# Attention over four layers: the first two slots reordered over the engines, and the last item's sums split over two engines

**Profile.** How to read it: one execution, slowest core, us unless ns; L and a number is a source line. 1 busy time by engine, 2 the same in 40 slices (tenths; PEclk the granted TensorE clock), 3 DMA queues, 4 the chain that set the end, 5 groups by cost and what they waited for, 6 DMA issues and landing times.

```text
span 3502.7 us, 70154 instructions
## 1 busy us (share of the span) xinstructions
PE 3365.6 (96%) x27438; PEld 1545.0 (44%) x27438; DVE 2354.6 (67%) x4447; ACT 1763.6 (50%) x2228; POOL 2187.3 (62%) x1050
## 2 busy tenths in 40 slices
PE   5999999999997888889999999999999999999998
PEld 2444444444442322234444444444444444444443
DVE  5666666666656788856676666666666666666666
ACT  3444444444455677764444444444444444444444
POOL 5877777767650000028777776777787677767775
PEclk8999999999999999999999999999999999999999
DMA  4000000000000000000000000000000000000000
GB/s 144 10 10 10 1 10 10 9 3 9 6 10 10 9 12 17 17 1 10 10 1 10 10 10 1 10 10 9 3 10 10 1 10 10 10 1 10 3 1 25
DMA packets 50177, 42.09 MB, mean 12 GB/s; under 512 B 4928, under 2 KB 42176, under 8 KB 49856
## 3 DMA queue, kind: packets, MB, share of 16 engines
q1 hardware_dynamic: 49136, 37.08, 3.5%
q10 hardware_dynamic: 720, 0.53, 0.1%
HBM read 32.36 MB, written 2.10 MB: 10 GB/s over the span
## 4 chain that ended last, share of the span: by engine, by line
PE 89%; ACT 3%; DVE 3%; POOL 2%; issue 2%; DMA 0%; ACTq 0%; POOLq 0%; DVEq 0%
PE ps_j L847 39%; PE ps_j L1036 19%; PE ps_st L996 13%; PE ps_sm L930 6%; PE ps_st L981 3%; PE ps_j L1023 3%; ACT pt L1445 2%; PE ps_sm L1010 2%; POOL acc L711 2%; PE ps_j L1056 1%; PE ps_st L930 1%; PE ps_j L939 1%; PE ps_j L1072 0%; PE ps_j L1047 0%; DVE nmg L1856 0%
## 5 line engine op out<-in xcount | busy, mean ns | idle before, releaser
L711 POOL TENSOR_TENSOR acc<-acc,pt 128x1024 f32<-128x1024 f32 x570 | 1365.5, 2396 | 438.8 <-ACT pt L1445 385.1
L1445 ACT ACTIVATE pt<-ps_st 128x1024 f32<-128x1024 f32 x768 | 742.5, 1019 | 447.2 <-PE ps_st L996 435.4
L1036 PE MATMUL ps_j<-pt,v 128*64 128x512 f32 x3040 | 694.2, 598 | 1.4 <-DVE q_l L1771 1.3
L1866 DVE CUSTOM_DVE_ANT_0 ps_sm<-ps_sm,bias_m,nmx 128x512 f32<-128x512 f32 x666 | 480.1, 756 | 274.6 <-PE ps_j L930 227.7
L847 PE MATMUL ps_j<-w_h,ctx_h 128*128 128x128 f16 x3072 | 533.0, 220 | 1.6 <-ACT rinv L1461 1.1
L847 PE MATMUL ps_j<-w_l,ctx_h 128*128 128x128 f16 x3072 | 532.0, 220 | 0.0
L847 PE MATMUL ps_j<-w_h,ctx_l 128*128 128x128 f16 x3072 | 531.9, 220 | 0.0
L1866 DVE CUSTOM_DVE_ANT_0 ps_sm<-ps_sm,bias_m 128x512 f32<-128x512 f32 x486 | 334.4, 706 | 195.6 <-PE ps_j L930 186.4
L732 POOL TENSOR_TENSOR o_un<-o_un,rinv 128x512 f32<-128x512 f32 x111 | 141.6, 1275 | 485.5 <-ACT rinv L1457 294.9
L1036 PEld LDWEIGHTS ps_j<-pt,v 128*64 128x64 f32 x3040 | 201.8, 136 | 407.6 <-issue 369.6
L1903 DVE RECIPROCAL rinv<-rinv 128x256 f32<-128x256 f32 x190 | 331.2, 1745 | 11.2 <-ACT rinv L1461 1.6
(11 more groups left out here) (182 smaller groups left out, 5490.0 us busy)
## 6 DMA issues: line engine op xcount, KB each, us to landing
w_raw<-wk SPq DMA_DIRECT2D x25, 256.0 KB, 2.8
pt<-ctx_t SPq DMA_DIRECT2D x6, 1024.0 KB, 8.1
w_raw<-wv SPq DMA_DIRECT2D x24, 256.0 KB, 3.6
wo_raw<-wo SPq DMA_DIRECT2D x28, 128.0 KB, 2.0
w_raw<-wq SPq DMA_DIRECT2D x24, 128.0 KB, 2.9
k_h<-k_l SPq DMA_DIRECT2D x72, 32.0 KB, 1.9
x<-x_t SPq DMA_DIRECT2D x4, 512.0 KB, 9.2
acc<-ctx_t SPq DMA_DIRECT2D x2, 1024.0 KB, 8.1
```

The lines of the kernel that those rows point to most:

```text
L711: G.tensor_tensor(total, first, pt[:, n % RING, :], ALU.add).then_inc(s_acc, 1)
L1036: last = MM(dst[h * HD:(h + 1) * HD, :], values_of(p)[:, kt, h * HD:(h + 1) * HD], pt[:, (units(p) + kt) % RING, h * TQ:(h + 1) * TQ], sta ...
L1445: A(pt[:, n % RING, :], src.rearrange("p h q -> p (h q)"), ACT.Exp).then_inc(s_exp, 1)
L1866: last = V.tensor_tensor_reduce(out=src, in0=src, in1=bias_m[:, t, half * HALF:(half + 1) * HALF], scale=-1.0, scalar=nmx[:, 0, t, h:h + 1 ...
```

**Old kernel.**

| what | value |
| --- | --- |
| median of 3 runs (lowest to highest) | 3505.33 us (3504.23 to 3508.11) |
| the profiled execution: its own time, its span | 3504.91 us, 3502.7 us |
| busy: TensorE, VectorE, ScalarE, GpSimd | 96%, 67%, 50%, 62% |
| TensorE busy, 0 to 20, 20 to 40, 40 to 60, 60 to 80 us | 2.53, 8.35, 16.73, 14.54 us |
| granted TensorE clock in these four | 1.00, 0.70, 0.79, 0.83 |
| TensorE busy, 120 to 140 us; 3480 to 3503 us | 20.00 of 20; 13.54 of 23 us |

**Reference program.**

```python
def wide_layer(hidden, ctx, mask_A, mask_B, Wq, Wk, Wv, Wo, bo, tokens_A, tokens_B):   # layers 0, 2, 3
    q, k, v = hidden @ Wq, ctx @ Wk, ctx @ Wv            # 16 heads of 64
    logits = einsum("bhqd,bhkd->bhqk", q, k) * 64 ** -0.5
    col_bias = zeros((HW, T))
    col_bias = col_bias.at[:, tokens_A].set((-20.0 * (1 - mask_A))[:, None])
    col_bias = col_bias.at[:, tokens_B].set((-20.0 * (1 - mask_B))[:, None])
    probs = softmax(logits + col_bias)
    return einsum("bhqk,bhkd->bhqd", probs, v).reshape(B, HW, 1024) @ Wo + bo + hidden

def grouped_layer(x, cond, wq, wk, wv, wo, norm_w):      # layer 1
    xn = x * rsqrt(mean(x * x) + 1e-5) * norm_w
    # 16 query heads of 16, 4 key/value heads, softmax(q k / 4) v
    return x + attention(xn @ wq, cond @ wk, cond @ wv) @ wo

# x is (4, 512, 256) fp32, ctx is (4, 1024, 512) fp32; the layers run 0, 1, 2, 3
```

**Change tried.**

- VectorE: the low part of context piece 0 comes ahead of the wait for the small inputs, then the weights' low part, then the five token rows of layer 0, then the low part of piece 1, then the mask's preparation. Before, the token rows stood after the low part of the first K half, in slot -2. VectorE also takes the low part of context piece 3 from GpSimd, in slot -1.
- GpSimd waits for the token rows (`s_ext_k`) before its first work. The high parts of x for batches 0 and 1 go from GpSimd to ScalarE.
- In slots -2 and -1, Q is projected ahead of the second half of K, and in slot -1 V's first half ahead of K's first half. The order of the PSUM banks and of ScalarE's and VectorE's readers follows; pieces of context and bias move with it on ScalarE.
- Last item: the exponential tiles 0 to 3 are added on GpSimd to one accumulator, tiles 4 to 7 on VectorE to the other (three additions each, where VectorE did seven), and the matmul with ones takes both, in four matmuls where there were two.

The hunk on `bank_users`, which repeats TensorE's new order, and the new semaphore `s_end_add_g` are left out here.

```diff
@@ -739,6 +747,16 @@
             def last_slot():
...
                 sums_lo(q)
+                for kt in range(1, 4):
+                    n, total = units(N - 1) + kt, acc[:, (N - 1) % 2, :]
+                    pool.wait_ge(s_exp, n + 1)
+                    if kt == 1:
+                        pool.wait_ge(s_sum, N - 2)
+                        first = pt[:, (n - 1) % RING, :]
+                    else:
+                        pool.wait_ge(s_end_add_g, kt - 1)
+                        first = total
+                    G.tensor_tensor(total, first, pt[:, n % RING, :], ALU.add).then_inc(s_end_add_g, 1)
                 normalize(q)
...
@@ -750,12 +768,10 @@
...
                 if s == -2:
-                    split_x_hi(0, 0)
+                    pool.wait_ge(s_ext_k, 1)
                     split_x_lo(0, 0)
                     context_lo(2)
-                    context_lo(3)
                 elif s == -1:
-                    split_x_hi(0, 1)
                     split_x_lo(0, 1)
...
@@ -1115,20 +1131,29 @@
...
                     sums(s - 1)
-                if far:
+                if s == -1:
+                    project_v(s + 1, 0)
+                elif far:
                     project_k(s + 2, 0)
...
                     rows_of_reciprocals(s - 1)
-                if nxt and has_values(s + 1):
-                    project_v(s + 1, 0)
-                if far:
+                if s < 0:
+                    if s == -1:
+                        project_k(s + 2, 0)
+                    project_q(s + 2, 0)
+                    score_block(2)
                     project_k(s + 2, 1)
-                    if not late_queries(s):
-                        project_q(s + 2, 0)
-                score_block(2)
+                else:
+                    if nxt and has_values(s + 1):
+                        project_v(s + 1, 0)
+                    if far:
+                        project_k(s + 2, 1)
+                        if not late_queries(s):
+                            project_q(s + 2, 0)
+                    score_block(2)
                 if past:
...
@@ -1304,10 +1329,13 @@
...
             def last_sums():
-                pe.wait_ge(s_end_add, ADDS)
-                for h in range(2):
-                    last = MM(end_sum[h * HD:(h + 1) * HD, :], ones[:, 0:HD], acc[:, (N - 1) % 2, h * TQ:(h + 1) * TQ],
-                              start=True, stop=True)
+                pe.wait_ge(s_end_add_g, 3)
+                for i in range(2):
+                    if i:
+                        pe.wait_ge(s_end_add, 3)
+                    for h in range(2):
+                        last = MM(end_sum[h * HD:(h + 1) * HD, :], ones[:, 0:HD],
+                                  acc[:, (N - 1 + i) % 2, h * TQ:(h + 1) * TQ], start=i == 0, stop=i == 1)
                 last.then_inc(s_end_sum, 1)
             def last_slot():
@@ -1433,7 +1461,7 @@
...
                         act.wait_ge(s_end_pv, k + 1)
-                        act.wait_ge(s_end_add, added(k))
+                        act.wait_ge(s_end_add_g, added(k))
                     elif grouped(q):
...
@@ -1527,9 +1555,14 @@
...
                 act.dma_start(dst, a[name]).then_inc(s_early, 16)
+            def split_x_hi(b):
+                act.wait_ge(s_x_in[b], 16)
+                A(of_batch(xh, b), of_batch(x32, b), ACT.Copy).then_inc(s_xs_h, 1)
+
             context_hi(0)
...
             context_hi(1)
+            split_x_hi(0)
             def wide_slot(s):
...
@@ -1556,32 +1589,37 @@
...
                 if s == -1:
+                    split_x_hi(1)
                     bias(2, 3)
+                    values(s + 1, 0)
+                    context(4)
+                    bias(4, 5)
                 if far:
                     keys_hi(s + 2, 0)
+                if s < 0:
+                    queries_hi(s + 2)
                 if s == -2:
...
                 elif s == -1:
+                    bias(6, 7)
                     context(5)
-                    bias(4, 5)
                 if now:
...
                     sums_out(s - 1)
-                if nxt and has_values(s + 1):
+                if s >= 0 and nxt and has_values(s + 1):
                     values(s + 1, 0)
...
                     output_hi(s - 1)
-                if far:
+                if s >= 0 and far:
                     if not late_queries(s):
...
                 elif s == -1:
-                    bias(6, 7)
                     context(6, 7)
...
@@ -1607,7 +1645,6 @@
...
                     bias(0, 1)
-                    context(4)
                 if now and s % B == 0:
...
@@ -1924,19 +1961,21 @@
...
             V.memset(ones_h[:], 1.0)
+            context_lo(0)
             dve.wait_ge(s_early, 16 * N_EARLY)
...
             link(V.tensor_tensor(tok_f[:], tok_f[:], tok_w, ALU.add))
+            weights_lo(0)
+            for step in range(5):
+                token_rows(0, step)
+            context_lo(1)
             link(V.tensor_scalar(mask_t, mask_t, -1.0, 1.0, ALU.mult, ALU.add))
...
             V.tensor_tensor(bias_q[:], mask_t, sq[:, 1, :], ALU.subtract).then_inc(s_init, 1)
-            context_lo(0)
-            weights_lo(0)
-            context_lo(1)
             def wide_slot(s):
...
@@ -1961,22 +2000,26 @@
...
                 peak()
-                if far:
+                if s != -1 and far:
                     keys_lo(s + 2, 0)
-                if s == -2:
-                    dve.wait_ge(s_init, 1)
-                    for step in range(5):
-                        token_rows(0, step)
                 peak()
...
                     reciprocal(s - 1, 1)
-                if far:
+                if s < 0:
+                    if s == -1:
+                        dve.wait_ge(s_ctx_l[1], 1)
+                        context_lo(3)
+                        keys_lo(s + 2, 0)
+                    queries_lo(s + 2)
+                elif far:
                     keys_lo(s + 2, 1)
                 peak()
-                if far and not late_queries(s):
+                if s >= 0 and far and not late_queries(s):
                     queries_lo(s + 2)
                 peak()
+                if s < 0:
+                    keys_lo(s + 2, 1)
                 if past:
...
@@ -2103,25 +2146,22 @@
             def last_add(kt):
                 p = N - 1
-                n, total = units(p) + kt, acc[:, p % 2, :]
+                n, total = units(p) + kt, acc[:, (p - 1) % 2, :]
                 dve.wait_ge(s_exp, n + 1)
-                if kt == 1:
-                    dve.wait_ge(s_sum, p - 1)
+                if kt == 5:
+                    dve.wait_ge(s_sum, p)
                     first = pt[:, (n - 1) % RING, :]
                 else:
-                    dve.wait_ge(s_end_add, kt - 1)
+                    dve.wait_ge(s_end_add, kt - 5)
                     first = total
...
             def last_slot():
                 p = N - 1
-                last_add(1)
                 second_half(p - 1)
-                last_add(2)
-                last_add(3)
                 reciprocal(p - 1, 0)
                 reciprocal(p - 1, 1)
-                for kt in range(4, 8):
+                for kt in range(5, 8):
                     last_add(kt)
...
```

More of the change, by code:

```diff
@@ L270, in bank_users @@
                     then("sum" if grouped(s - 1) else "pvb", s - 1)
-                if far:
+                if s == -1:
+                    then("v0", s + 1)
+                elif far:
                     then("k0", s + 2)
-            if s == -1:
-                then("bias", 4)
-                then("bias", 5)
+            if s < 0:
+                if s == -1:
+                    then("bias", 4)
+                    then("bias", 5)
+                    then("k0", s + 2)
+                then("q0", s + 2)
+                if s == -1:
+                    then("bias", 6)
+                    then("bias", 7)
+                then("k1", s + 2)
             if past:
                 then("rb" if grouped(s - 1) else "sum", s - 1)
-            if nxt and has_values(s + 1):
-                then("v0", s + 1)
-            if far:
-                then("k1", s + 2)
-                if not late_queries(s):
[L283 to L286, removed]
+            if s >= 0:
+                if nxt and has_values(s + 1):
+                    then("v0", s + 1)
+                if far:
+                    then("k1", s + 2)
+                    if not late_queries(s):
+                        then("q0", s + 2)
             if past:
@@ L501, in build @@
         s_done = sem("s_done")
+        s_end_add_g = sem("s_end_add_g")
         s_end_add = sem("s_end_add")
@@ L1124, in wide_slot @@
                     rows_of_reciprocals(s - 1)
-                if nxt and has_values(s + 1):
-                    project_v(s + 1, 0)
-                if far:
-                    project_k(s + 2, 1)
-                    if not late_queries(s):
-                        project_q(s + 2, 0)
-                score_block(2)
```

(14 more changed lines are left out.)

**Predicted.** TensorE is gapless after about 120 us, so only the first two slots, set by the token rows' end, and the end can gain: 9 + 1 + 1.4, 11.4 us off 3505.3, gives 3493.9, range 3489 to 3499.5.

**Effect.** The edit hardly moved the run time (-0.22%).

| | before | after |
| --- | --- | --- |
| median of 16 runs each (lowest to highest) | 3505.27 us (3504.23 to 3508.24) | 3497.92 us (3496.56 to 3499.08) |
| ratio, 95% interval | | 0.9978 (0.9970 to 0.9986) |
| the profiled execution: its time, its span | 3504.91, 3502.7 us | 3498.58, 3496.4 us |

The change takes 7.4 us off, 0.22%, by the medians, and 6.3 us by the two profiled executions. The forecast was 3493.9 us, 11.4 us less than before, with a range from 3489 to 3499.5: the direction holds and the time is in the range, near its slow end, but only 7.4 of the 11.4 us came.

The account below looks back on a forecast made before the run.

Parts of the forecast that it names:

- two token rows were stretched by GpSimd: Start, VectorE: two rows took 4.97 us beside GpSimd's pieces, one ahead 1.29; uncontended, rows end near 18.5 instead of 35.6.
- x's low part would cost 3.7 us behind them: Start, GpSimd: x's low part, now held until the token rows are done, goes back in series behind them, 3.7 us.
- the bias matmuls would start near 27.5 us, 9 us saved: Start, TensorE: after rows, x's low part, Q, second K half and two conversions, bias matmuls start near 27.5, not 36.5.
- 3.9 to 6.8 us for Q and the second K half: Start, TensorE: 18 matmuls, 3.9 to 6.8 us by the pace of 12 in 4.56, or faster.
- slot -1 would win 1 us more: Slot -1: may win 1 us, as shorter idle keeps the clock up and GpSimd loses work; slot 0 starts near 60.
- GpSimd's 12 us less of work: Slot -1: GpSimd loses some 12 us of work, one of two reasons given for the 1 us gain.
- three additions on VectorE would end near 3487.5 and save 1.4 us at the end: End, VectorE: four additions up to 3490.1 become three closely following the exponentials, done near 3487.5; 1.4 us counted.
- the second pair of sum matmuls: End, TensorE: the added pair puts 1.08 us back, within the 1.4 us counted for the end.
- The rival that put the time at 3513: Slots 0 and 1: late piece 3 delays piece 7's load, GpSimd gives back all gain plus waits; slower by over 0.2%: 0.03.

**Why the prediction was right in direction and too large in size.**

The main cause of the 7.4 us is the end of the contention between GpSimd and VectorE over SBUF, the memory that both read and write, at the start; 1.0 us comes from the end of the kernel. The kernel before with one wait added on GpSimd, which holds its context pieces until VectorE's token rows are done, and nothing else changed, took 3500.73 us against 3505.84 (ratio 0.9983, 0.9973 to 0.9992), and a second time 3498.26 against 3504.70 (0.9980, 0.9970 to 0.9990); the full change had 0.9978 (0.9970 to 0.9986). These two took 5.1 and 6.4 us off with the end as it was, and the profiled execution of the changed kernel gained 5.4 us up to the first exponentials of slot 0. So the rest of what the change does at the start shows no gain beside that one line.

What the contention looks like is plain in the trace of the kernel before:

```profile
25.64 4.97 DVE L1826 SCALAR_TENSOR_TENSOR v_rms<-iota_sb,tok_f,v_rms 128x1024 f16<-128x1024 f16 x1
30.64 4.96 DVE L1828 SCALAR_TENSOR_TENSOR ext_k<-y_rms,flags_sb,v_rms 128x1024 f16<-128x1024 f16 x1
...
29.49 5.03 POOL L688 TENSOR_TENSOR ctx_l<-acc,ctx_h 128x2048 f16<-128x2048 f32 x1
```

There a token row of 1.28 us of work began at 25.64 while a GpSimd subtraction ran that was over near 29.5, and ended at 30.6, 1.1 us behind it; GpSimd's next one, 4.06 us when alone, took 5.03 and ended at 34.5, and the next row, begun at 30.64, ended at 35.6. Each waits for the other whole, rather than both running slower. The Trainium skill says this in "SBUF — State Buffer", section "Who interferes with whom": VectorE contends with GpSimd when it has two SBUF inputs or runs in a mode that uses its second port, and whichever of the two issues first has the ports that they share for its whole instruction, while the other blocks. The trace agrees: 4.97 us is the rest of one instruction and 1.1 us more. VectorE's maxima, which read their scores from PSUM, stayed at 0.70 to 0.76 us beside GpSimd.

Step by step:

- That two token rows were stretched by GpSimd and that nothing else held them: right. They fell from 4.97 to 1.28 us each, and the rows ended at 17.9 us where 18.5 was forecast.
- That x's low part would cost 3.7 us behind them: about right, 4.22 us; Q started at 22.35 us, forecast 22.2. But this price was itself a blocked one. The same operation took 2.13 us when VectorE left it alone.
- That the bias matmuls would start near 27.5 us, 9 us saved: this step failed. The one that waits for K's low part, ahead of the first scores, started at 29.95, 6.5 us saved. The forecast named 3.9 to 6.8 us for Q and the second K half and then counted with about 4; they took 6.1 us. TensorE had idled 5.19 us before Q, its granted clock in the window from 20 to 25 us was 0.50, and Q's matmuls followed one another at 0.43 us, where in the kernel before, coming straight from K, they followed at 0.22. This is some 1.5 of the 2.1 us; most of the rest is the pause before the second K half, which waited for the first half's low part behind the mask's preparation. The section "What's actually happening" of the Trainium skill's "TensorE: Matmul & The Clock Gate" gives the array two clocks, 1.2 and 2.4 GHz, and ties the lower one to idle time. The trace agrees, with 0.50 behind the idle 5.19 us.
- That slot -1 would win 1 us more: wrong in sign. From that bias matmul to slot 0's first exponentials it took 36.27 us instead of 35.17. The change puts a context piece's low part on VectorE there; it began at 41.69, beside a GpSimd piece that ran from 40.50, and took 5.03 us where 2.29 is its time alone, so K's low part came late and TensorE waited 2.04 us. The forecast took GpSimd's 12 us less of work for a gain and never asked what the moved piece would run beside. With this piece back on GpSimd the stretch took 33.56 us, 2.7 less: some 1.3 of it up to the scores behind that wait, and 1.5 in the twelve matmuls of K's second half after them, which took 4.21 us at a granted clock of 0.67 with the piece on VectorE and 2.70 at 1.00 without. But the same stretch also differed by 2.75 us between two executions of one kernel, and the times do not decide (ratio 0.9974, 0.9963 to 0.9985, against 0.9978), so how much of the lost microsecond is the piece and how much the clock stays open.
- That three additions on VectorE would end near 3487.5 and save 1.4 us at the end: the end came 1.0 us earlier. Counted from the last copy of the sums (`rinv`) on ScalarE, the rest took 24.5 us in three profiled executions with the old end and 23.5 to 23.6 in five with the new. Two errors met here. VectorE's last addition came 1.0 us earlier by that count and not 2.6, since the additions, 1.24 us when GpSimd is idle, took 2.45 beside GpSimd's own new addition and 2.0 each beside its work for the item before. And the second pair of sum matmuls, priced at 1.08 us, cost nothing: it ran while TensorE had to wait for VectorE anyway.
- The rival that put the time at 3513, through context piece 7 loaded late: it did not come. GpSimd took that piece at 61.03 us, 5.3 us earlier than before, and from slot 0 to the last copy of the sums the kernels differ by 0.12 us.

The sum of the terms as measured, 6.5 less 1.1 plus 1.0 less 0.1, is 6.3 us, the difference of the two profiled executions; the forecast's terms were 9, 1 and 1.4. All three came out smaller, and the time lies in the range only because that reached 5.6 us to the slow side.

One thing that the forecast did not see at all decides whether this change pays. With the wait for the token rows, ahead of GpSimd's first work, taken out of the changed kernel the time went back to 3504.47 us (ratio 0.9995). The rows ended only 1.4 us later; what cost the time was a mask operation that took 4.16 us instead of 0.49, because GpSimd's context piece 2 now fell on it, and TensorE stood 8.55 us behind the K half's low part queued after it. It was the change itself that had put the mask's preparation there: in the kernel before it was over at 12.96 us, before GpSimd's work began at 14.35, and in the changed kernel it ran from 20.15 to 24.66. With GpSimd waiting for the masks, just ahead of that piece, the time was 3499.12. Likewise the second K half ahead of Q in slot -2 let GpSimd come to that piece early, a mask operation took 4.16 us, and the time was some 4 us longer (3501.93; its executions took 3501.16 to 3502.59, those of the changed kernel 3496.56 to 3499.08).

**What to carry to other kernels.**

Before moving a short VectorE operation, ask what GpSimd runs at that moment: an operation of 0.5 to 1.3 us that falls on a GpSimd instruction of 4 us takes up to 5, and everything queued behind it on VectorE pays, PSUM banks too. Look for the one wait that keeps the two apart before reordering four engines; here one line gave what the whole rearrangement of the start gave. And price matmuls that follow an idle stretch at the lower clock: twelve of 512 columns took 4.2 us where seven of them went at its pace, one every 0.43 us, and 2.7 us at the full one.

**What the runs showed of the hardware that was not expected.**

- Blocking goes both ways and is not limited to two-input operations: single-input mask operations (`TENSOR_SCALAR`, 512 columns, SBUF to SBUF) took 2.34 and 4.16 us beside GpSimd instead of 0.43 to 0.49, and GpSimd's piece 5.0 instead of 4.06.
- Two executions of one kernel with the same start up to 29.6 us had different clocks from 35 to 45 us (0.84 and 1.00 against 0.60 and 0.75) and reached slot 0 2.64 us apart. The order of the program was the same, so a gain of this size at a start needs repeated times, not one profile.
- The granted clock in the windows does not show the slow start of TensorE's first matmuls: in the kernel before they began 0.40 to 0.43 us apart from 17.47 to 20.85 us, the pace that goes with 0.50 elsewhere, in windows whose granted clock reads 1.00. So the pace of equal matmuls says more than that column there.
